# Holding every fourth of the first 32 row gathers until the one before it has landed

### What is the reference?

```python
xn  = layernorm(x)                                   # x: (3125, 256) f32
msg = edge_weight[:, None] * xn[dst]                 # one row of 256 for each of 50000 edges
agg = segment_sum(msg, src, 3125) + (1 + eps) * xn
h   = relu(relu(agg @ W1 + b1) @ W2 + b2)
x   = x + normalise(h) * scale + offset
x   = x + top2_experts(layernorm(x))                 # 8 experts, 256 -> 1024 -> 256, gelu
```

### What was edited?

Of the gathers counted from 0, numbers 4, 8, 12, 16, 20, 24 and 28 each begin only after the gather before it has signalled its landing. All other gathers, and all other engines, keep their waits.

```diff
+    DRAIN = 4
     LEAD = 2 * HB
...
                 for t in range(T0[c], T0[c] + CH[c]):
                     if t >= RING:
                         pool.wait_ge(tile_free, t - RING + 1)
+                    if t % DRAIN == 0 and 0 < t < RING:
+                        pool.wait_ge(gathered[(t - 1) % RING], 16 * ((t - 1) // RING + 1))
                     pool.indirect_dma_start(
                         out=ring[:, t % RING * 2 * D:(t % RING + 1) * 2 * D], out_offset=None, in_=xl_d,
                         in_offset=bass.IndirectOffsetOnAxis(ap=rec_i[:, t:t + 1].bitcast(U32), axis=0),
                     ).then_inc(gathered[t % RING], 16)
```

### What does the profiler show before the change?

How to read it: one execution, slowest core, us unless ns; L and a number is a source line. 1 busy time by engine, 2 the same in 40 slices (tenths; PEclk the granted TensorE clock), 3 DMA queues, 4 the chain that set the end, 5 groups by cost and what they waited for, 6 DMA issues and landing times.

```text
span 1254.8 us, 26275 instructions
## 1 busy us (share of the span) xinstructions
PE 880.5 (70%) x6929; PEld 618.0 (49%) x6930; DVE 764.3 (61%) x1702; ACT 533.6 (43%) x1698; POOL 669.5 (53%) x673
## 2 busy tenths in 40 slices
PE   2383287557676566665667675884469999999994
PEld 1131143234333233332556554674457777887883
DVE  4675189665876466665666567896735455555553
ACT  7982178014562055630011003662435555555552
POOL 3845666564665666666677527121534444445442
PEclk9995599766887587876776687995689999999998
DMA  4114322234332333323344321552022233232321
GB/s 125 63 48 134 89 85 79 74 89 98 88 86 80 89 88 86 89 82 121 120 152 156 105 92 37 155 162 90 1 64 47 42 50 50 42 50 42 50 46 21
DMA packets 59615, 102.51 MB, mean 82 GB/s; under 512 B 10298, under 2 KB 43048, under 8 KB 59400
## 3 DMA queue, kind: packets, MB, share of 16 engines
q0 software_dynamic: 29520, 65.96, 21.5%
q1 hardware_dynamic: 30008, 35.55, 8.9%
HBM read 84.27 MB, written 17.20 MB: 81 GB/s over the span
## 4 chain that ended last, share of the span: by engine, by line
PE 50%; DVE 22%; issue 13%; another core or an unknown queue 4%; ACT 4%; DVEq 3%; DMA 3%; POOL 1%; SPq 1%; POOLq 0%; ACTq 0%
PE bank L1055 8%; PE bank L857 5%; PE bank L896 5%; PE bank L1041 4%; PE bank L894 4%; PE bank L1043 4%; PE bank L1042 4%; DVE RA L1617 4%; PE bank L1057 3%; PE bank L895 3%; DVE Wall L1617 3%; DVEq L1608 2%; PE bank L907 2%; DVE RB L1602 2%
## 5 line engine op out<-in xcount | busy, mean ns | idle before, releaser
L725 POOL DMA_INDIRECT Wall<-xl_d,gbuf x391 | 395.6, 1012 | 241.9 <-SPq L594 120.1
L1141 ACT ACTIVATE Wall<-Wall 128x128 f32<-128x128 f16 (+1 forms) x782 | 229.9, 384 | 265.1 <-DVE Wall L1535 194.4
L894 PE MATMUL bank<-Wall,RB 128*128 x488 | 166.3, 341 | 136.0 <-DVE Wall L1617 89.4
L1617 DVE TENSOR_TENSOR RA<-RA,bank 128x256 f32 x244 | 101.8, 417 | 209.8 <-remote 102.2
L785 POOL DMA_INDIRECT out_dram<-RA,slot_tok x56 | 100.6, 1796 | 161.3 <-ACT RA L1264 140.3
L1258 ACT ACTIVATE RA<-bank,b1T 128x128 f32<-128x128 f32 x448 | 127.7, 368 | 119.7 <-PE bank L1043 119.6
L1041 PE MATMUL bank<-RA,Wall 128*128 128x128 f16 x896 | 175.0, 220 | 0.4 <-issue 0.2
L1042 PE MATMUL bank<-RA,Wall 128*128 128x128 f16 x896 | 174.9, 220 | 0.0
L1043 PE MATMUL bank<-RA,Wall 128*128 128x128 f16 x896 | 174.8, 220 | 0.0
L1055 PE MATMUL bank<-Wall,RA 128*128 x448 | 169.1, 379 | 2.4 <-DVE RA L1854 0.6
L896 PE MATMUL bank<-Wall,RB 128*128 x488 | 166.1, 340 | 5.4 <-issue 5.4
(11 more groups left out here) (316 smaller groups left out, 1537.6 us busy)
## 6 DMA issues: line engine op xcount, KB each, us to landing
stage<-in_L_ffn_W SPq DMA_DIRECT2D x10, 1024.0 KB
Wall<-xl_d,gbuf POOLq DMA_INDIRECT x391
Wall<-in_L_ffn_W SPq DMA_DIRECT2D x6, 1024.0 KB, 6.5
Wall<-in_x SPq DMA_DIRECT2D x4, 640.0 KB, 6.9
xl_d<-Wall SPq DMA_DIRECT2D x4, 640.0 KB
out_dram<-RB SPq DMA_DIRECT2D x4, 640.0 KB
xn_d<-RA SPq DMA_DIRECT2D x4, 640.0 KB
RB<-in_x SPq DMA_DIRECT2D x1, 1792.0 KB
```

The costliest lines, as they stand in the source:

```text
L725: pool.indirect_dma_start(out=ring[:, t % RING * 2 * D:(t % RING + 1) * 2 * D], out_offset=None, in_=xl_d, in_offset=bass.IndirectOffsetOn ...
L894: mm(o, high, ring[:, bass.ds(at, D)], start=True, stop=False)
L1141: last = act.activation(hi_word[:, n % SR, k * S:(k + 1) * S], hi_hot[:, n // HB % 2, n % HB // 2, 0:S, n % 2], ACT.Copy, scale=pay[k][:, ...
L1617: dve.tensor_tensor(a, a, agg_out(n), ALU.add).then_inc(agg_added, 1)
```

### What were the times without the change?

| | before |
|---|---|
| time, median of 3 runs | 1256.44 us (1256.36 to 1259.27) |
| the profiled execution's own time | 1256.58 us |
| its span in the trace | 1254.8 us |
| PE busy | 880.5 us (70%) |
| DVE busy | 764.3 us (61%) |
| ACT busy | 533.6 us (43%) |
| POOL busy | 669.5 us (53%) |
| gathers (L725) | 391, 1012 ns each on POOL, 103.2 to 712.7 us |
| chain that ended last | PE 50%, DVE 22%, issue 13% |

### Faster or slower?

The edit cost 0.6% of the run time.

| | before | after |
|---|---|---|
| time, median of 11 runs | 1256.44 us | 1264.59 us |
| ratio, after to before | | 1.006 (95% interval 1.0044 to 1.0076) |
| span of the profiled execution | 1254.8 us | 1261.3 us |
| POOL busy | 669.5 us | 670.6 us |
| gathers, mean on POOL | 1012 ns | 1013 ns |

A forecast was written before the change was run, and what follows sets the result against it. From 120 to 157 us no engine's work was taken to bound the kernel; engines stalled behind the unbroken stream of gathers. About 30 us lost, less about 10 us, gives 20 us less: 1237 us, range 1224 to 1258.

The forecast's parts named there:

- That the engines are stopped by the gathers and would come back in pauses of about 2 us: Between 120 and 157 us engines stall behind unbroken gathers; four gathers plus a landing, 6.6 us, give nearly the good rate.
- the 30 us that the prediction had put down as lost: From 120 to 157 us PE did about 7 us of work, so about 30 of 37 us are lost.
- late instructions: PE's gaps between matmuls of one step, 1.77 us, were read as instructions arriving late behind the stream of gathers.
- the path that sets the end: The about 30 us lost count at the end, since steps, sorting and all later stages follow in order.
- That a landing takes 1.6 us and the first wait is longer: Each of seven added waits lasts about 1.6 us; the first is longer, as other loads fill queues until about 119 us.
- the 12 to 20 us of the forecast: The last of the first 32 gathers was to begin 12 to 20 us later than before.
- That steps held by their tiles and stalls that stay take back about 10 us: Steps waiting for later gathers' tiles, and some remaining stalls, take about 10 us from the 30 us.
- the predicted +20: The forecast's net gain: 30 - 10 = 20 us less, 1237 us.
- The rival that was named: Pauses of 1.6 us are too short; engines stall until the last gather lands some 10 us later: 1266 us; slower 0.15.

### Why was the prediction wrong?

**The main cause.** The pauses did free the engines, but none of the 29.4 us that this won by step 8 reached the end. From step 8 to step 30 the steps had to wait for the paused gathers and gave back 10.1 us. When the last pause was over, the ring had room, GpSimd ran 30 gathers (28 to 57) back to back from 156.5 to 194.8 us, and VectorE stood still for 18.4 us during them, TensorE and ScalarE with it, as they had stood still during the first 37 before. From step 30 to step 35 the changed kernel took 32.0 us, the kernel before 6.3 us; the 25.7 us between them are more than what was left of the gain. And even without the returned stall little of the gain would have counted: the rest of the program goes by the start of the 81st gather, and with the 80th where it was before, freed engines could have brought that forward by only 5.3 us (below).

**That the engines are stopped by the gathers and would come back in pauses of about 2 us: right as to the effect.** From 120 to 140 us TensorE ran 140 matmuls instead of 30, and at step 8 the changed kernel was 29.4 us ahead (130.99 against 160.35 us), close to the 30 us that the prediction had put down as lost. That late instructions are what stops them is not shown (below).

**That the lost time lies on the path that sets the end: wrong.** With no pauses, but gathers 12 to 79 held to 12 steps ahead (each begins only when TensorE's steps have come within 12 of it), VectorE had no stop of 3 us from 125 to 200 us and was 26.0 us ahead at step 8, and yet the kernel was only 5.5 us faster (1250.06 against 1255.57 us on one chip).

**That a landing takes 1.6 us and the first wait is longer: nearly right.** The pauses show 2.0 to 2.1 us of idle time each, the first 4.8 us, 17.1 us in all, and the last of the 32 gathers began 16.8 us later, inside the 12 to 20 us of the forecast. The 1.6 us were taken from the stretch in which data still moved; what the wait of 2.0 to 2.1 us holds beyond that was not looked at by itself. The Trainium skill says in "Perfetto Trace Analysis", section "DMA Instruction — SWDGE (GPSIMD)", that the profiler ends such an instruction when its descriptors are made, not when its data is there. The trace agrees: a gather is 0.95 us long on POOL, and the next one that waits for it starts some 2.1 us after its end.

**That steps held by their tiles and stalls that stay take back about 10 us: the first part right, the second badly undersized.** From step 8 to step 30 the changed kernel took 37.8 us (130.99 to 168.79) and the kernel before 27.7 us (160.35 to 188.04): 10.1 us, while gathers 8 to 30 themselves began 37.9 us apart, so the steps went at the pace of the paused gathers. That is the whole of the predicted term. The return of the stall after the last pause, 25.7 us, was in no term. So the sum is 29.4 - 10.1 - 25.7 = -6.4 us at step 35 instead of the predicted +20, and about that lag stays to the last step (6.3 us) and in the span (1261.3 against 1254.8 us).

**The wrong steps, in one sentence each:** the prediction took the stall for a property of the first 32 gathers and put its return, 25.7 us, at nothing, although what it had read from the rows was a property of a long row of gathers without a gap, and it did not ask what GpSimd would do with a free ring once nothing held it. And it put all of the 30 us on the path to the end, where, with the 80th gather where it was, 5.3 us were to be had.

**The rival that was named**, pauses too short for the engines to recover, 1266 us, hit the time but not the cause: the engines did recover in them.

**Shown by changing it.** With four further pauses, up to gather 56, the row began at gather 56 instead of 28, and VectorE's stop of 18.1 us came at step 60 instead of step 32; the kernel took 1264.9 us, no better. With the pauses kept and gathers 32 to 79 held to 12 steps ahead, the row was 16 gathers, the stop 8.7 us and the time 1259.95 us, 0.25% over the kernel before instead of 0.6%. With the pauses kept and gathers 28 to 79 held to 8 steps ahead, rows of 23 and 18 gathers were left, with stops of 6.7 and 12.4 us, and it was again 0.25%. With no pauses at all, but gathers 12 to 79 held to 12 steps ahead, the kernel was faster than before by 0.44% (1250.1 against 1255.6 us). With the same hold ended at gather 31, a row of 24 gathers followed, VectorE stopped for 9.3 us during it, and the ratio was 0.9998 (0.9983 to 1.0014).

**Pauses and returned stall, side by side.** Four of these kernels differ in two things: how the first 32 gathers were kept back, and whether gathers 32 to 79 were held as well. Time over that of the kernel before, each ratio to about 0.2%:

| | gathers 32 to 79 free | held to 12 steps ahead |
|---|---|---|
| pauses in the first 32 | 1.0060 | 1.0025 |
| a hold to 12 steps ahead from gather 12, no pauses | 0.9998 | 0.9956 |

Holding the later gathers is worth 0.35% in the first line and 0.42% in the second; a hold in place of the pauses is worth 0.62% and 0.69% in the two columns. So both have a part in the slowdown, and the pauses have the larger one, as far as they can be told apart: the stop behind the pauses was 18.4 us and that behind the hold 9.3 us, so the difference between the lines can hold some of the stall too.

**Why even the good variants give most of it back.** The stretch before was not as lost as it looked: POOL began 37 gathers in it, and the steps then drew on a full ring. The end follows the 81st gather, the first of the second chunk: from its start to the end of the span it is 1023.5 us before and 1022.5 us after, and 1019.1 to 1024.2 us in all five other kernels, one profiled execution each and on two chips. Before and after, it waits 5.6 us for the second chunk's records, which VectorE makes after 65 of its additions; with the hold and no pauses it follows the 80th gather at once:

```profile
224.71 0.95 POOL L725 DMA_INDIRECT Wall<-xl_d,gbuf  x1 [0.30 <-SPq L594]
231.30 0.94 POOL L725 DMA_INDIRECT Wall<-xl_d,gbuf  x1 [5.64 <-DVEq L1565]
```

```profile
232.15 0.95 POOL L728 DMA_INDIRECT Wall<-xl_d,gbuf  x1 [0.31 <-issue]
238.74 0.95 POOL L728 DMA_INDIRECT Wall<-xl_d,gbuf  x1 [5.64 <-DVEq L1568]
```

```profile
223.05 0.95 POOL L727 DMA_INDIRECT Wall<-xl_d,gbuf  x1 [0.30 <-issue]
224.31 0.94 POOL L727 DMA_INDIRECT Wall<-xl_d,gbuf  x1 [0.31 <-issue]
```

So engines that hurry can save the 5.6 us less the 0.3 us between two gathers, 5.3 us, and more only if the 80th gather comes sooner too. With the hold (third fence) it came 1.7 us sooner than before, and the 81st 7.0 us sooner; that is what is left of 26.0 us. In the changed kernel the 80th gather came 7.4 us later than before, so even with the records ready at once it would have been slower, by some 2 us. POOL's waits of before from 103 to 243 us, and under them those of after (us in total, times, longest):

```profile
POOL Wall L725 <- DVEq L1565: 32.7, 2, 27.0
POOL Wall L725 <- SPq L594: 22.3, 17, 5.8
```

```profile
POOL Wall L728 <- DVEq L1568: 32.6, 2, 27.0
POOL Wall L728 <- DMA Wall<-xl_d,gbuf: 17.1, 7, 4.8
POOL Wall L728 <- SPq L595: 10.9, 10, 4.5
```

The pauses put 17.1 us into the stream of gathers, and its waits for a free slot (SPq) fell by only 22.3 - 10.9 = 11.4 us: 5.7 of the 7.4 us by which the 80th gather came later. The wait for records (DVEq, with the one before the first gather) is the same. The 81st gather came 7.4 us later as well, and so did VectorE's addition of step 60 (231.05 against 223.61 us): in the changed kernel the records, and the steps that VectorE does ahead of them, set its start.

**What stays open.** The pauses and the returned stall are not separated to the last us. The length of a row does not give the length of the stop: with a row of 17 gathers VectorE stopped for less than 3 us, with one of 16 for 8.7, with two of 24 for 9.3 and 18.1 us. How a row of gathers stops the other engines was not isolated. It may look like late instructions: before the change TensorE had a gap of 1.8 us between matmuls of one step that wait for nothing, and after it VectorE's addition of step 32 ran at 192.8 us though TensorE had finished that step before 173 us. The DMA queues' lines, from 122 to 163 us before, from 166 to 201 us after, and from 125 to 160 us after:

```profile
q0 software_dynamic: 1318, 3.63, 30.2%
```

```profile
q0 software_dynamic: 1146, 3.12, 31.0%
```

```profile
q0 software_dynamic: 951, 2.62, 26.6%
q8 instruction: 1, 0.02, 0.2%
q14 instruction: 2, 0.02, 0.2%
```

In the two stalls (first and second fence) the queues named "instruction" moved nothing; in the paused stretch of after they did. But the first two fences reach past the end of the stalls: VectorE was at work again from 156.4 us before and from 192.8 us after, and no packet of these queues is seen until 163 and 201 us. So the trace does not show the engines waiting for such a packet, and engines that stand still also ask for nothing. The Trainium skill says in "Runtime: NRT & Kernel Launch", section "Instruction fetch mechanics", that each sequencer refills a small instruction memory in blocks through a DMA queue of its own, and that the cost of this is mostly hidden. No run of this study shows that cost by itself.

### What carries over to other kernels?

A stall that goes away at the place of the change has to be looked for again just behind it: ask what the held engine does on the first moment when nothing holds it, above all when much of a ring has become free meanwhile. To break up a burst, holding the producer to a distance from its consumer through the whole first chunk (gathers 12 to 79 held to 12 steps ahead) was worth 0.44% here; pausing it over the first 32 items cost 0.6%, and ending the hold at gather 31 gave nothing. And before a stretch of idle engines is priced as lost, look at what the one busy engine gets done in it for those that come later, and at the next start that all of the rest waits for: here, with the gathers before it where they were, the 81st could come only 5.3 us sooner.

### What did the runs show of the hardware that was not expected?

During a row of 30 gathers of 128 KB, begun every 1.25 us with the DMA engines at a share of 0.31 to 0.38 and 92 to 107 GB/s, VectorE stopped for 18.4 us without a wait that the trace shows; TensorE stood for 20.5 us and ScalarE for 24.0 us, and both came back just behind VectorE. Gaps of about 2 us after every fourth gather were enough to prevent such a stop, and so were gaps of 0.7 to 2.0 us after every one to five gathers (between gathers 15 and 32) in the kernel with a hold alone. Also, the same kernel of before took 1255.57 us on one chip and 1248.68 us on another, as much as the whole effect of the change, so only ratios on one chip can be compared here.
